# Stacking heads with 32-row matmuls, and turning the maxima of an attention's first two heads by themselves

### What does this kernel compute?

```python
q = split_heads(tokens @ Wq + bq)          # 16 heads of width 8, 256 tokens
k = split_heads(context @ Wk + bk)
scores = jnp.einsum('bhqd,bhkd->bhqk', q, k) * scale    # + causal mask, mask or ALiBi
attn = jax.nn.softmax(scores, axis=-1)
out = jnp.einsum('bhqk,bhkd->bhqd', attn, v)
# last one: (softmax(q1 k1) - lambda * softmax(q2 k2)) @ v
```

### Which lines change?

Stack matmuls read the 32 rows of their quarter instead of all 128, and those of several slots (up to four, on different rows) are issued one after another for each part and half; each slot has its own PSUM bank, so the banks and the order of the copies change. All stacks of an attention of 16 heads are built before its first scores. The lead is five heads at first; the maxima of heads 0 and 1 have a buffer, a split (DVE), a turn and a copy of rows of their own, those of heads 2 and 3 follow after the first pair (split by GpSimd), and the two missing heads are scored after the second pair, so that the lead is seven again. Fillers are added in the leads and around them. In the first attention DVE copies keys and values later, after the residual is added.

```diff
 def of_context(a, by_vector=()):
-    return [("K", a, i, i, "V" if i in by_vector else "S") for i in range(4)]
+    return [("K", a, i, (2, 3, 6, 7)[i], "V" if i in by_vector else "S") for i in range(4)]
...
+LEAD, FIRST_LEAD = 7, 5
...
+        MAXIMA = tile("maxima", 3, TT, 64 // PER_GROUP, PER_GROUP)
...
+        def stack_part(slot, part, half):
...
+            rows = slice(32 * quarter, 32 * quarter + 32)
+            return nc.tensor.matmul(PS[:, bank, T * half:T * half + T], select[rows, quarter, half, part, :],
+                                    top16(parts[rows, a % 2, part, :]), start=(part == 0 and half == 0), stop=(part == 2),
+                                    skip_group_check=True)
+
+        def stack_parts(slots, part):
+
             for half in range(2):
...
+                for slot in slots:
+                    last = stack_part(slot, part, half)
+                    if part == 2 and half == 1:
+                        last.then_inc(stacked, 1)
+
+        def stack(pe, *slots):
+            for slot in slots:
+                wait_for_copies_out(pe, SLOTS[slot][3], slot)
...
             for part in range(3):
...
+                stack_parts(slots, part)
...
+        def turn_first_maxima(pe, g):
+            pe.wait_ge(maxima_split, 2 * turns(g) - 2)
+            if g >= 1:
+                pe.wait_ge(maxima_rows, turns(g) - 2)
+            turn_buffer(2)
...
         def heads_on_tensor(pe, first, count, values, slot, slots, causal=False, alibi=False, masked=False):
             group, end, groups = first // PER_GROUP, first + count, count // PER_GROUP
             pe.wait_ge(values_copied, values)
             pe.wait_ge(values_padded, 2)
-            stack(pe, slot)
-            slot += 1
-            for i in range(LEAD):
+            for i in range(FIRST_LEAD):
                 if i < 3:
                     wait_for_copies_out(pe, SCORE_BANKS[i], slot)
-                scores(pe, first + i, first, causal, alibi, masked, WARM_LEAD if i == 6 and slot == slots and not masked else 0)
-                if i == 5:
-                    turn_maxima(pe, group)
-                if i in AFTER_SCORES and slot < slots:
-                    stack(pe, slot)
-                    slot += 1
-            for _ in range(2 if count > HEADS else 1):
-                if slot < slots:
-                    stack(pe, slot)
-                    slot += 1
+                elif not masked:
+                    warm_lead(pe, slot, causal or alibi, count)
+                scores(pe, first + i, first, causal, alibi, masked)
+                if i in (2, 4) and slot < slots:
+                    stack(pe, slot, slot + 1)
+                    slot += 2
+            wait_for_copies_out(pe, 7, slot)
+            turn_first_maxima(pe, group)
             wait_for_copies_out(pe, TURNED_BANKS[0], slot)
             wait_for_copies_out(pe, TURNED_BANKS[1], slot)
+            wait_for_copies_out(pe, 6, slot)
+            if not masked:
+                keep_warm(pe, 3, 6)
             for j in range(groups):
-                pair(pe, first + 4 * j, first, end, causal, alibi, masked)
+                lead = LEAD if j else FIRST_LEAD
+                pair(pe, first + 4 * j, first, end, causal, alibi, masked, lead)
                 if j == 0:
                     wait_for_copies_out(pe, TURNED_BANKS[2], slot)
-                    for _ in range(2):
-                        if slot < slots:
-                            stack(pe, slot)
-                            slot += 1
+                    if not masked:
+                        keep_warm(pe, 2, 6)
+                    turn_maxima(pe, group)
+                    if not masked:
+                        keep_warm(pe, 3, 6)
...
+                pair(pe, first + 4 * j + 2, first, end, causal, alibi, masked, lead)
                 if j == 0:
+                    if slot < slots:
+                        stack(pe, slot, slot + 1)
+                        slot += 2
+                    for i in range(FIRST_LEAD + 4, LEAD + 4):
+                        scores(pe, first + i, first, causal, alibi, masked)
                     wait_for_copies_out(pe, 7, slot)
...
         def heads_on_scalar(act, first, count, scale, slot, slots, causal=False):
-            for _ in range(min(SLOTS_IN_LEAD, slots - slot)):
+            for _ in range(min(4, slots - slot)):
                 copy_stack(act, slot)
                 slot += 1
-            copy_rows(act, first // 4)
-            for _ in range(2 if count > HEADS else 1):
-                if slot < slots:
-                    copy_stack(act, slot)
-                    slot += 1
+            copy_first_rows(act, first // 4)
             for i in range(count):
                 n = first + i
                 exponentials(act, n, scale, causal)
-                for _ in range(2 if i == 1 else 1 if i == 3 else 0):
+                if i == 1:
+                    copy_rows(act, n // 4)
+                for _ in range(2 if i == 3 else 0):
                     if slot < slots:
                         copy_stack(act, slot)
                         slot += 1
-                if i % 4 == 2 and i + 6 < count:
+                if i == 3 or i % 4 == 2 and 6 <= i < count - 6:
                     copy_rows(act, n // 4 + 1)
...
-                if i == 3:
-                    split_maxima(dve, first // 4)
+                if i == 1:
+                    split_first_maxima(dve, first // 4)
...
-                stack(pe, 0)
+                pe.wait_ge(values_copied, 1)
+                stack(pe, 0, 1, 2, 3)
                 norm_variance(pe, 2)
-                stack(pe, 1)
-                stack(pe, 2)
-                keep_warm(pe, 2, 7)
+                keep_warm(pe, 14, 0)
                 pe.wait_ge(normed, 3)
                 project(pe, "x0_q", XN, QUERIES_AT, queries_projected)
-                stack(pe, 3)
-                stack_by_part(pe, 4, 0)
-                heads_on_tensor(pe, 0, 16, 1, 5, 8, causal=True)
+                keep_warm(pe, 3, 0)
+                stack_by_part(pe, range(4, 8), 0)
+                keep_warm(pe, 4, 0)
+                heads_on_tensor(pe, 0, 16, 1, 8, 8, causal=True)
...
-                stack_first(pe, 1, 8, 9)
-                heads_on_tensor(pe, 16, 16, 2, 10, 16)
+                stack_first(pe, 1, range(8, 11), range(11, 15))
+                pe.wait_ge(values_copied, 2)
+                stack(pe, 15)
+                heads_on_tensor(pe, 16, 16, 2, 16, 16)
...
-                stack(pe, 36)
-                stack(pe, 37)
-                stack_by_part(pe, 38, 4)
+                wait_for_copies_out(pe, 7, 42)
+                stack_by_part(pe, range(38, 42), 4, 3)
+                keep_warm(pe, 6, 7)
                 pe.wait_ge(queries_copied_in, 6)
-                heads_on_tensor(pe, 64, 32, 5, 39, 48)
+                heads_on_tensor(pe, 64, 32, 5, 42, 48)
...
-                dve.wait_ge(keys_projected, 1)
-                nc.vector.tensor_scalar(KSPLIT[:, 0, 0, :], KEYS_AT, C("x0_kb"), None, ALU.add).then_inc(keys_copied_in, 1)
-                copy_values(dve, 1, "x0_vb")
```

More of the change, by code:

```diff
@@ L286, in build @@
         KSELECT = KSELECT32.bitcast(BF16).rearrange("p (s u i m) -> p s u i m", s=4, u=2, i=3)
-        MAXIMA = tile("maxima", 2, TT, 64 // PER_GROUP, PER_GROUP)
-        ROWS32 = sb("maxima_as_rows", [128, 2 * T // 2])
-        ROWS = ROWS32[:, :].bitcast(BF16).rearrange("p (g t) -> p g t", g=2)
+        MAXIMA = tile("maxima", 3, TT, 64 // PER_GROUP, PER_GROUP)
+        ROWS32 = sb("maxima_as_rows", [128, 3 * T // 2])
+        ROWS = ROWS32[:, :].bitcast(BF16).rearrange("p (g t) -> p g t", g=3)
         OFFSETS32 = sb("alibi_offsets", [128, HEADS * SEQ // 2])
@@ L482, in split_keys @@
                                     ALU.subtract).then_inc(keys_split, 1)
-        def stack_part(slot, part):
+        def stack_part(slot, part, half):
             side, a, quarter, bank, _ = SLOTS[slot]
             select, parts = (KSELECT, KSPLIT) if side == "K" else (QSELECT, QSPLIT)
-            for half in range(2):
[L490 to L493, removed]
@@ L498, in stack, with stack_by_part @@
+        def stack(pe, *slots):
+            for slot in slots:
+                wait_for_copies_out(pe, SLOTS[slot][3], slot)
+            if SLOTS[slots[0]][0:2] == ("Q", 5):
                 pe.wait_ge(queries_split, 12)
             for part in range(3):
[L500 to L505, removed]
+                stack_parts(slots, part)
+        def stack_by_part(pe, slots, a, warm=0):
+            for slot in slots:
+                wait_for_copies_out(pe, SLOTS[slot][3], slot)
@@ L506, in stack_by_part @@
             for part in range(3):
+                keep_warm(pe, warm, 7)
                 pe.wait_ge(queries_copied_in if part == 0 else queries_split, a + 1 if part == 0 else 2 * a + part)
-                last = stack_part(slot, part)
-            last.then_inc(stacked, 1)
+                stack_parts(slots, part)
```

(125 more changed lines are left out.)

67 lines of the change are left out of this document (33 added, 34 removed).

### What does the profiler show before the change?

One profiled execution on the slowest core, in us unless ns is written; L12 is line 12 of the kernel. 1 busy time (PEld: TensorE's weight loads), 2 busy tenths in 40 slices (PEclk: granted clock), 3 DMA queues, 4 the chain that ended last, 5 costly groups with the idle time before them and its releaser, 6 DMA issues.

```text
span 372.7 us, 8408 instructions; the slowest of 8 cores (367.2 to 372.7 us)
## 1 busy us (share of the span) xinstructions
PE 335.9 (90%) x2730; PEld 235.6 (63%) x2730; DVE 166.2 (45%) x435; ACT 177.4 (48%) x405; POOL 36.3 (10%) x104
## 2 busy tenths in 40 slices
PE   0978989989999899999998889999999999888986
PEld 0666656667665467667676777977765476544565
DVE  0342274255527525762143323435346526476423
ACT  1466456364416734443565233227036645777541
POOL 0550000042110110000011000000010021010000
PEclk9998999999999999999899999789999999999999
DMA  7999960000000000000000000000000000000000
GB/s 165 318 317 221 366 223 2 2 2 2 0 2 1 2 3 2 2 1 2 0 3 2 0 3 0 2 0 3 0 1 2 2 3 2 2 2 2 3 2 15
DMA packets 4633, 15.61 MB, mean 42 GB/s; under 512 B 651, under 2 KB 2603, under 8 KB 3952
## 3 DMA queue, kind: packets, MB, share of 16 engines
q1 hardware_dynamic: 4592, 15.08, 13.8%
HBM read 14.95 MB, written 0.13 MB: 40 GB/s over the span
## 4 chain that ended last, share of the span: by engine, by line
PE 76%; DVE 8%; issue 7%; ACT 6%; DMA 2%; DVEq 0%; SPq 0%; ACTq 0%
PE banks L391 9%; PE banks L490 8%; PE banks L676 5%; PE banks L786 5%; PE banks L586 3%; PE banks L403 2%; PE banks L396 2%; PE banks L669 2%; PE banks L1124 2%; PE banks L1177 2%; PE banks L1191 2%; PE banks L703 2%; PE banks L851 2%; DMA constants<-in_consts 2%; PE banks L429 2%
## 5 line engine op out<-in xcount | busy, mean ns | idle before, releaser
L391 PE MATMUL banks<-constants 128*128 128x256 bf16 x473 | 65.6, 287 | 0.0
L391 PEld LDWEIGHTS banks<-constants 128*128 128x128 bf16 x473 | 48.5, 104 | 13.2 <-issue 2.0
L1015 DVE TENSOR_REDUCE maxima<-banks 128x2 f32<-128x512 f32 x73 | 47.1, 687 | 18.2 <-PE banks L586 12.8
L956 ACT ACTIVATE arena<-banks 128x512 f32<-128x512 f32 x76 | 42.8, 597 | 25.7 <-PE banks L703 22.0
L586 PE MATMUL banks<-key_stacks,query_stacks 64*128 64x256 bf16 x192 | 33.7, 268 | 0.4 <-ACT key_stacks L555 0.2
L676 PE MATMUL banks<-query_stacks,key_stacks 64*128 64x256 bf16 x192 | 30.2, 266 | 4.3 <-ACT maxima_as_rows L938 2.2
L676 PEld LDWEIGHTS banks<-query_stacks,key_stacks 64*128 64x128 bf16 x192 | 14.2, 94 | 17.4 <-issue 17.0
L490 PE MATMUL banks<-query_parts,query_selectors 128*128 128x256 bf16 x144 | 20.8, 275 | 2.5 <-ACT key_stacks L555 0.8
L786 PE MATMUL banks<-arena,values_and_ones 128*32 128x256 f32 (+1 forms) x304 | 22.6, 381 | 0.2 <-issue 0.2
L399 ACT ACTIVATE squared_tokens<-banks 128x256 f32<-128x256 f32 x13 | 5.0, 385 | 37.4 <-PE banks L396 37.4
L555 ACT ACTIVATE key_stacks<-banks 128x512 bf16<-128x512 f32 (+1 forms) x28 | 13.4, 505 | 15.4 <-PE banks L490 15.1
(11 more groups left out here) (554 smaller groups left out, 640.3 us busy)
## 6 DMA issues: line engine op xcount, KB each, us to landing
weights<-in_w SPq DMA_DIRECT2D x2, 1378.0 KB, 27.8
weights<-in_w SPq DMA_DIRECT2D x1, 1636.0 KB, 20.6
weights<-in_w SPq DMA_DIRECT2D x1, 1635.5 KB, 13.5
alibi_offsets<-in_offsets SPq DMA_DIRECT2D x2, 512.0 KB
weights<-in_w SPq DMA_DIRECT2D x1, 962.0 KB, 26.3
weights<-in_w SPq DMA_DIRECT2D x1, 961.5 KB, 23.2
key_selectors<-in_kselect SPq DMA_DIRECT2D x1, 768.0 KB, 8.4
query_selectors<-in_qselect SPq DMA_DIRECT2D x1, 768.0 KB, 8.3
```

Of the source, the lines that this page charges most:

```text
L391: nc.tensor.matmul(PS[:, bank, 0:T], ONES16[:, 0:128], ONES16[:, 0:T], start=True, stop=True)
L956: nc.scalar.activation(PT[:, n % 8, :], turned_bank(n), ACT.Exp, scale=scale).then_inc(heads_raised, 1)
L1015: last = nc.vector.tensor_reduce(top, source.rearrange("p (q k) -> p q k", q=TT), AX.X, ALU.max)
```

### How long did it take before?

| | |
|---|---|
| time, median of 3 runs (lowest to highest) | 372.17 us (371.93 to 372.99) |
| profiled execution: its own time | 374.25 us |
| its span (slowest of 8 cores; all cores 367.2 to 372.7) | 372.7 us |
| PE busy | 335.9 us, 90% |
| ACT busy | 177.4 us, 48% |
| DVE busy | 166.2 us, 45% |
| stack matmuls (L490), 2 x 144 | 20.8 + 20.0 us busy, 275 ns each |
| fillers (L391), 473 | 65.6 us busy, 287 ns each |
| maximum of a head (L1015), 73 | 687 ns each |
| exponential of a head (L956), 76 | 597 ns each |
| copy of a stack (L555), whole ones and halves | 505 and 532 ns each in the mean |

### What was predicted before the run?

After the lead PE sets the pace (90% busy), so each attention's third-pair start was judged: +0.9 + 0.4 - 0.8 - 0.9 - 2.0 = -2.4 us, giving 369.8 us, range 366.0 to 372.4 us.

### What happened to the run time?

Slower: a run takes 2.1% more time than it did.

The changed kernel took 380.41 us (median of 4 runs, 379.34 to 381.75), the kernel before 372.38 us beside it: ratio 1.0209, 95% interval 1.0173 to 1.0246. It is 8 us slower, where 2.4 us faster was forecast.

What follows compares the result with a forecast made beforehand.

Steps and rivals of the forecast that it cites:

- the cost of the longer chain in three attentions: Head 7, scored in the second pair: maximum, split, turn and copy about 3.3 us; counted as later only in causal and second.
- DVE's masking: Masked attention: its masking on DVE holds the lead, so the third pair starts only about 0.8 us earlier.
- the 2.0 us: Last attention: three waits for stacks go, so the third pair starts near 322.6 instead of 324.61 us, 2.0 us earlier.
- The first query stack: Last attention: the query stacks are ready at 311.6 us, as before.
- The strongest way to the other side: All five attentions: head 7's longer road costs 0.9 us more than counted in each, giving 374.3 us; chance of slower 0.14.
- the stacks' time mostly hidden: Stacks: 48 x 0.65 us becomes roughly a third, but most stood in leads where ACT's copies or the maxima decide.
- The later key and value copies of the first attention: First attention, DVE: moving these copies falls into slack and changes nothing.

### Why was the prediction wrong?

**What was forecast.** 369.8 us, from the start of each attention's third pair: +0.9, +0.4, -0.8, -0.9 and -2.0 us. Measured 380.4 us.

**The main cause.** Turning the maxima of heads 0 and 1 by themselves, with only five heads scored ahead, makes the maximum of head 7 late. It is scored in the second pair, which itself waits for the copied rows of heads 2 and 3, behind the first two exponentials; then maximum, split, turn and copy follow one another before the third pair can start. With the two turns and the lead of five heads undone, and the 32-row stacks and fillers in the leads kept, the kernel took 372.1 us, 0.9983 of the kernel before, against 1.0209: they cost 2.3%, more than the whole loss.

**The step that failed: the cost of the longer chain in three attentions.** The forecast named this chain. For the causal and the second attention it made the third pair later by 0.9 and 0.4 us, and it came 1.6 and 0.6 us later. In the second one the steps are nearly as forecast: the second pair starts 13.9 us behind the norm, as worked out, and the road of head 7 takes 3.4 us instead of 3.3. For the masked, the ALiBi and the last one I forecast 0.8, 0.9 and 2.0 us earlier; it came 0.7, 0.1 and 1.1 us later. There I counted what the new stacks give and not what the two turns cost: in the kernel without the two turns the third pairs of the masked and the ALiBi attention are 0.8 and 1.0 us earlier than before, nearly the forecast figures, and with them the gain is gone. In the masked attention I let DVE's masking set the time, but the wait from the second pair to the third rose from 2.2 to 4.4 us, and GpSimd's split, behind the maximum of head 7, ended last ahead of the turn.

In the last attention two terms were wrong. The new stacks give less than the 2.0 us: 0.6 us in the kernel without the two turns. And I left out that the turn uses bank 7, which ACT empties of the last stack only after the first four exponentials. PE was idle 1.30 us ahead of that turn, although the split had ended 1.33 us before it, where the turn of the second attention followed its split by 0.35 us; by these two rows the bank costs about 1.0 us, an estimate. So here the bank, and not the maximum of head 7, held the turn. The first query stack, which I put at 311.6 us as before, is copied from 311.78 to 312.44 in the row of the kernel before; the first scores come 7.3 us behind the norm, 7.15 before, so nothing hangs on that reading.

Together the third pairs are 4.0 us later instead of 2.4 us earlier. At full clock the five stages take 192.9 us instead of 189.9, 3.0 us more: 1.5 in the causal attention, 0.5 in the second, 0.4 in the masked and 0.6 in the last, so that the masked and the last one make up some of it behind the third pair.

**The step that was missing: the clock.** I summed only delays and let the idle PE cost nothing more. On the slowest core PE was busy 0.63 of 2 us in the wait of the second attention ahead of the third pair, and on 7 of 8 cores the granted clock then fell to its lower level for some microseconds (35.3 to 37.1 us for the stage instead of 34.05; the core with 37.1 had lost it once before, in the lead). In the last attention it fell on 6 of 8, on two of them first just ahead of the first pair, behind a wait of 1.2 us for the copies of the stacks, which is no part of the chain of head 7. On the slowest core the clock is 5.7 of the 8.7 us that the five stages grew. Fillers in the waits ahead of the third pair of all attentions but the masked one, with the third pairs as late as before, held the clock at 1.00 in the second attention on all cores and in the last on 7 of 8 (the eighth lost it ahead of the first pair), and brought the time from 1.0209 to 1.0122 of the kernel before. They are not a full cure: another fall, behind the masked attention, then came on all 8 cores.

The Trainium skill, page "TensorE: Matmul & The Clock Gate", table of "Why this matters for your kernels", warns of long idle gaps of PE between bursts of matmuls, as they bring the lower clock back. Here the gaps were short: on the slowest core PE was idle 0.29, 0.59 and 0.79 us in that wait, with a few matmuls between, and the clock still fell on most cores; the measurement decides: here short gaps counted too.

**The strongest way to the other side** that I gave was this chain, 0.9 us more in each attention, 374.3 us. It was the right place and, with the chain at full clock 5.4 us over my sum (+3.0 for -2.4) where I allowed for 4.5, nearly the right size. That alone would have been above the range, whose upper end was 372.4 us; the clock took the time the rest of the way.

**What was right.** Four 32-row matmuls do run together: 24 of them take 0.86 us, on 128 rows 2.88 us. I called the stacks' time mostly hidden and forecast a small gain from them. The kernel with the new stacks and without the two turns agrees: 0.9983, not separable from 1, though its five stages at full clock are 1.5 us shorter than before. What it keeps back is partly in the causal attention, 1.0 us longer than before. There the first pair starts at 11.65 us (11.2 before), behind fillers between the scores:

```profile
48.37 0.39 PE L394 MATMUL banks<-constants 128*128 128x256 bf16 x2
48.54 0.39 ACT L987 ACTIVATE maxima_as_rows<-banks 128x256 bf16<-128x256 bf16 x1 [2.41 <-PE banks L695]
...
49.18 0.50 PE L394 MATMUL banks<-constants 128*128 128x256 bf16 x3
49.36 0.29 DVE L1057 TENSOR_REDUCE maxima<-banks 128x1 f32<-128x128 f32 x1 [0.28 <-PE banks L640]
49.62 0.28 PE L718 MATMUL banks<-query_stacks,key_stacks 64*128 64x256 bf16 x1
```

The rows of that kernel (timeline, core 5) had been copied from 48.54 to 48.93, and the pair started at 49.62 behind the last three fillers. That these fillers are the cause was not run by itself. The other part is the clock, lost in the lead of the second attention on 4 of 8 cores. With 128-row stacks in the changed kernel's order the time was 394.0 us, about 13.5 us more than with 32-row ones: the order of the change, all stacks first, leans on the thin matmuls.

The Trainium skill, same page, section "Measured speedup vs the span model", states a speedup of 3.07 times for four row tiles of 512 columns. Here it is 3.3 times (2.88 over 0.86 us) for 256 columns, near that and a little above.

**A small miss.** The later key and value copies of the first attention I called slack; with them, and PE's wait for them, moved in the kernel before, the first norm started 1.2 us earlier in the mean of the cores of one profile. This stays an indication.

### What carries over to other kernels?

Starting a pipeline earlier by running fewer items ahead can move the wait instead of removing it: here the first pairs came 0.5 to 2.6 us earlier and the third pairs 0.1 to 1.6 us later. Follow the last item of the second batch through every engine to the point from which the bottleneck engine runs without waits, and compare that point, not the first output. Where thinner work is put in place of long work on TensorE, the time saved can become idle PE (in the kernel without the two turns 1.00 of 4 us in the lead of the second attention, none in the kernel before), and the clock has to be counted as a term of its own, on the slowest core. And when a PSUM bank is shared by two uses, add the copy that frees it to the chain of each.

### What did the runs show that I had not expected?

- Idle PE in pieces, 1.37 of 2 us with matmuls in between, was followed by the lower clock on 7 of 8 cores; the same instructions on the eighth ran at 1.00 throughout. The penalty differs from core to core (0 to 3.0 us in the second attention, the 3.0 with a second fall in the lead), and the slowest core sets the time.
- A fall can come elsewhere: with fillers in four attentions, the clock fell behind the fifth, the masked one, on 8 cores instead of 2, to 0.61 and 0.53 in 2 us each, where the code was the same and PE's records, many of matmuls of 1 and 9 columns, had filled 2.00 of 2 us.
- 24 stack matmuls in four row groups took 0.86 us instead of 2.88 us, with one LDWEIGHTS for each.
